# Second layer's head with thread 0 one product ahead, six unread gathers, ten more unread products, and turned halves copied by VectorE

### Which function is being tuned?

```python
x = _layernorm(x + _L0_ffn_ref(x, L0_ffn_Wg, L0_ffn_W1, L0_ffn_W2, L0_ffn_W3), axis=-1)
x = _layernorm(x + _L1_attn_ref(x, L1_attn_Wq, L1_attn_bq, L1_attn_Wk, L1_attn_bk, L1_attn_Wv, L1_attn_bv, L1_attn_Wo, L1_attn_bo), axis=-1)
# _L0_ffn_ref, for each expert e
u = jnp.einsum('bsd,dh->bsh', x, W1[e]); v = jnp.einsum('bsd,dh->bsh', x, W2[e])
h = u * jax.nn.sigmoid(u) * v
y = jnp.einsum('bsh,hd->bsd', h, W3[e])
out = out + y * weights[..., e][..., None]
# _L1_attn_ref
q = heads(x @ Wq + bq); k = heads(x @ Wk + bk); v = heads(x @ Wv + bv)
```

### Which lines change?

The head's stages are dealt out differently. TensorE's order was turn 0, turn 1, keys 0, keys 1, queries 0, queries 1, values 0, values 1; it becomes turn 0, keys 0, turn 1, queries 0, keys 1, queries 1, values 0, values 1. The order of VectorE and of ScalarE in the head comes out as it was. The unread products between the layers go from 40 to 50. The copy of the turned hidden rows of each split tile goes from ScalarE to VectorE. GpSimd issues a gather of 128 rows that nobody reads after each of the last four scatters of the first layer, and one after each of the first two stores of the second layer. One semaphore is renamed.

```diff
-IDLE_TURN, IDLE_LAYERS, IDLE_ROWS, IDLE_SCORES, IDLE_RESULT, IDLE_MIXED, IDLE_ROUTE = 4, 40, 20, 4, 12, 24, 2
+IDLE_TURN, IDLE_LAYERS, IDLE_ROWS, IDLE_SCORES, IDLE_RESULT, IDLE_MIXED, IDLE_ROUTE = 4, 50, 20, 4, 12, 24, 2
...
-TURNS_HEAD = (3, 3, 1, 1, 1, 1, 1, 1, 1, 1, 1, 1, 1, 1, 1, 1, 1, 1)
+TURNS_HEAD = (3, 2, 3, 3, 2, 1, 1, 2, 2, 3)
...
-            return 16 * (len(range(k, TILES0, XBUFS)) + sum(len(tiles_of(x, True)) for x in range(k, e + 1, XBUFS)))
+            unread = 1 + (k < 2)
+            return 16 * (len(range(k, TILES0, XBUFS)) + unread + sum(len(tiles_of(x, True)) for x in range(k, e + 1, XBUFS)))
...
# ScalarE
-            def turned_back(j):
-
-                p = j % 2
-                act.wait_ge(S("t_T"), j - WHOLE0 + 1)
-                nc.scalar.activation(slots0[p].hT.rearrange("p m t -> p (m t)"), bank(p, 0), ACT.Copy).then_inc(S("t_hT"), 1)
...
             for j in range(TILES0):
                 gate0(j)
-                if j > WHOLE0:
-                    turned_back(j - 1)
...
-            turned_back(TILES0 - 1)
             outputs0(TILES0 - 1)
...
# VectorE
+            def turned_back(j):
+
+                p = j % 2
+                dve.wait_ge(S("t_T"), j - WHOLE0 + 1)
+                dve.wait_ge(S("t_y"), j - 1)
+                v.tensor_copy(slots0[p].hT.rearrange("p m t -> p (m t)"), bank(p, 0)).then_inc(S("t_hT"), 1)
+
...
             for j in range(TILES0):
+                if j > WHOLE0:
+                    turned_back(j - 1)
                 if j + 1 < TILES0:
                     turned0(j + 1)
                 hidden0(j)
...
                     weigh(1, False)
+            turned_back(TILES0 - 1)
...
# GpSimd
+            def unread(k):
+
+                g.indirect_dma_start(x0t[k][:, :], None, sent0[:, :], bass.IndirectOffsetOnAxis(ap=idx0[:, k:k + 1], axis=0)
+                                     ).then_inc(S(f"t_in{k}"), 16)
...
                 if j + XBUFS < TILES0:
                     gather0(j + XBUFS)
+                else:
+                    unread(j % XBUFS)
             pool.wait_ge(S("c_weights"), c_loads)
+
+            def store1(p, n):
+                store(p, n, X1)
+                if n == 0:
+                    pool.wait_ge(S(f"t_in{p}"), 16 * (len(range(p, TILES0, XBUFS)) + 1))
+                    unread(p)
 
             play(head1, stages)
             for order in order1:
-                play(order, stages | {"store": lambda p, n: store(p, n, X1)})
+                play(order, stages | {"store": lambda p, n: store1(p, n)})
```

More of the change, by code:

```diff
@@ L518, in send @@
                         sp.dma_start(to[:, :, k, :], xres[:, tile:tile + NT, :]
-                                     ).then_inc(S("first_rows" if rows is early0 else f"sent{layer}"), 16)
+                                     ).then_inc(S("rows_moved" if rows is early0 else f"sent{layer}"), 16)
             fills = [sent0[PICKS:, :], sent1[PICKS:, :]] + [outs1[FILL * k:FILL * (k + 1), :] for k in range(4)]
@@ L524, in fill @@
                 sp.dma_start(rows.rearrange("(t p) d -> p t d", p=P), zeros[:, :].unsqueeze(1).broadcast_to([P, rows.shape[0] // P, D])
-                             ).then_inc(S("first_rows"), 16)
+                             ).then_inc(S("rows_moved"), 16)
             for n in range(1, PAIRS):
@@ L1407, in gather0 @@
                     pool.wait_ge(S("indexed"), 1)
-                    pool.wait_ge(S("first_rows"), 16 * (6 + 4 * (PAIRS - 1)))
+                    pool.wait_ge(S("rows_moved"), 16 * (6 + 4 * (PAIRS - 1)))
                 if j == SURE:
```

### What does the profiler show before the change?

The page is one execution under the profiler, slowest core; times in us unless marked ns, Lnnn a source line. Parts: engine busy times, 40 slices in busy tenths (PEclk is TensorE's granted clock), DMA queues, the critical chain, the costliest instruction groups (busy, mean ns, idle before and its releaser), DMA issues.

```text
span 1146.8 us, 20797 instructions
## 1 busy us (share of the span) xinstructions
PE 1000.0 (87%) x8618; PEld 714.5 (62%) x8618; DVE 611.0 (53%) x1387; ACT 430.9 (38%) x568; POOL 250.1 (22%) x276
## 2 busy tenths in 40 slices
PE   6889889889987888999997698889879987986885
PEld 3666566566665888996445474656656574753664
DVE  2653753753877463332224836757584669655433
ACT  1533533533524445555641343152415414231112
POOL 0310310310211232333321130131103012103641
PEclk9999999999999899999998999999999999997998
DMA  6014313213201961111112000200100010005526
GB/s 186 1 42 147 110 42 123 72 42 117 77 1 67 370 207 39 51 47 47 42 33 78 1 5 2 75 2 5 50 25 2 6 37 2 1 1 162 167 77 220
DMA packets 63949, 79.72 MB, mean 70 GB/s; under 512 B 12640, under 2 KB 57584, under 8 KB 62832
## 3 DMA queue, kind: packets, MB, share of 16 engines
q1 hardware_dynamic: 53392, 61.15, 16.1%
q0 software_dynamic: 5376, 14.69, 3.9%
q10 hardware_dynamic: 5088, 2.56, 0.9%
HBM read 45.35 MB, written 33.03 MB: 68 GB/s over the span
## 4 chain that ended last, share of the span: by engine, by line
PE 60%; DVE 16%; ACT 13%; issue 5%; DMA 2%; POOL 2%; another core or an unknown queue 1%; ACTq 0%; SPq 0%; DVEq 0%; POOLq 0%
PE ps L1496 8%; PE ps L1831 7%; ACT sb_arena L641 6%; DVE sb_arena L873 6%; PE ps L1632 5%; PE ps L1654 3%; PE ps L1859 3%; PE ps L1842 3%; PE ps L1702 3%; PE ps L1757 3%; DVE sb_arena L877 3%; PE ps L1540 2%; PE ps L1878 2%; PE ps L1968 2%; DVE ps L894 2%
## 5 line engine op out<-in xcount | busy, mean ns | idle before, releaser
L641 ACT ACTIVATE sb_arena<-ps 77x2048 f32<-77x2048 f32 (+1 forms) x64 | 116.1, 1884 | 25.3 <-PE ps L1586 24.1
L1496 PE MATMUL ps<-sb_arena,sb_wreg 128*128 128x256 f32 (+1 forms) x512 | 110.0, 364 | 6.0 <-issue 3.8
L1375 POOL TENSOR_TENSOR sb_arena<-sb_arena,sb_neghalf 128x2 f32<-128x2 f32 x40 | 28.7, 718 | 394.3 <-DVE sb_arena L839 394.3
L1496 PEld LDWEIGHTS ps<-sb_arena,sb_wreg 128*128 128x128 f32 (+1 forms) x512 | 89.0, 195 | 22.7 <-issue 8.3
L1831 PE MATMUL ps<-sb_arena 128*128 128x128 f32 x800 | 101.0, 281 | 2.2 <-ACT sb_arena L755 2.0
L1831 PEld LDWEIGHTS ps<-sb_arena 128*128 128x128 f32 x800 | 97.8, 197 | 4.4 <-ACT sb_arena L755 2.8
L1604 PE MATMUL ps<-sb_arena 32*77 32x256 f32 (+1 forms) x1024 | 73.3, 401 | 28.5 <-ACT sb_arena L641 15.9
L755 ACT ACTIVATE sb_arena<-sb_arena 128x1024 f32 x72 | 76.0, 1057 | 17.7 <-issue 13.9
L873 DVE TENSOR_REDUCE sb_arena<-ps 128x8 f32<-128x2048 f32 x32 | 71.1, 2284 | 3.5 <-PE ps L1560 3.5
L1604 PEld LDWEIGHTS ps<-sb_arena 32*77 32x77 f32 (+1 forms) x1024 | 41.6, 166 | 48.1 <-ACT sb_arena L641 27.1
L1445 POOL DMA_INDIRECT outs<-sb_arena,sb_idx x36 | 36.4, 1011 | 146.7 <-ACT sb_arena L739 146.7
(11 more groups left out here) (284 smaller groups left out, 1903.9 us busy)
## 6 DMA issues: line engine op xcount, KB each, us to landing
sb_arena<-in_m_w SPq DMA_DIRECT2D x8, 1536.0 KB, 10.3
sent<-sb_xres SPq DMA_DIRECT2D x32, 256.0 KB, 2.6
sb_arena<-outs SPq DMA_DIRECT2D x16, 512.0 KB, 6.0
outs<-sb_zeros SPq DMA_DIRECT2D x4, 1664.0 KB, 9.7
sent<-sb_zeros SPq DMA_DIRECT2D x2, 2560.0 KB, 13.7
sb_arena<-in_m_w SPq DMA_DIRECT2D x16, 256.0 KB
early<-sb_xres SPq DMA_DIRECT2D x12, 256.0 KB, 2.9
sb_arena<-in_xT SPq DMA_DIRECT2D x8, 256.0 KB, 3.1
```

Source lines behind the costliest of these rows:

```text
L641: nc.scalar.activation(dst, src, ACT.Exp).then_inc(S(f"h_PT{p}"), 1)
L1496: ins = mm(dst[:, m * cols:(m + 1) * cols], wt[0:rows, k, m * P:(m + 1) * P], src[0:rows, k, 0:cols], start=(k == 0), stop=(k == KC - 1))
```

### How long did it take before?

| what | value |
|---|---|
| median time of 3 executions | 1149.99 us (1148.73 to 1152.53) |
| time of the profiled execution | 1148.56 us |
| span of the profiled execution | 1146.8 us |
| TensorE (PE) busy | 1000.0 us (87%) |
| VectorE (DVE) busy | 611.0 us (53%) |
| ScalarE (ACT) busy | 430.9 us (38%) |
| GpSimd (POOL) busy | 250.1 us (22%) |
| mean granted TensorE clock | 0.976 of full speed |

### What was expected?

One chain bounds the border: last expert tile, scatter, fetch, VectorE's mixing, turn 1, TensorE's projections. Gains 1.7 + 1.4 + 0.4 = 3.5 us, with the tail 4.0, net about 3.8 us: 1146.2 us, 8 in 10 within 1142.5 to 1149.8.

### What happened to the run time?

The edit hardly moved the run time (-0.38%).

| what | before | after |
|---|---|---|
| median time | 1154.91 us (20 runs, 1148.73 to 1161.73) | 1149.49 us (20 runs, 1145.55 to 1156.22) |
| ratio after to before | | 0.9962, 95% interval 0.9946 to 0.9977 |
| time of the profiled execution | 1148.56 us | 1150.01 us |
| span, mean granted clock | 1146.8 us, 0.976 | 1148.3 us, 0.968 |

The account below looks back on a forecast made before the run.

Parts of the forecast that it names:

- The price of the gathers: At the border, the last unread gather shares DMA engines with the fetch: 0.3 us cost; second layer's two mostly off the chain.
- its way to a slower kernel: Gathers hold up the fetch and GpSimd's second-layer roots, whose shifted order costs clock later: 1154 us; chance of slower 0.09.
- 1.7 by the order: In the head, keys 0 fill TensorE's hole before turn 1, taking one projection of 1.7 us off the chain.
- 1.8 by a clock that ten more unread products hold up: In the head, holes under 2 us keep the clock up: 1.4 us gained in the projections, 0.4 us in turn 1.
- a clock that falls all the same: At the border, the case that the clock falls despite the ten more products: 2 us of gain remain.
- the last tile: Last expert tile: VectorE copies the turned rows, so ScalarE's copying of weights ends last; 0.5 us saved.
- Nothing behind the head gives the start back: After the head, scores follow directly, so the earlier start is kept in full.
- The split tiles: Inside the split tiles TensorE has no idle time, so the moved copy changes nothing there.

### Why was the prediction wrong in its reasons, though its ratio came out near?

The prediction was 1146.2 us from a median of 1149.99 us, 0.33% faster; measured were 1149.49 us against 1154.91 us, 0.38% faster by the ratio (0.9962, 0.9946 to 0.9977). The ratio nearly agrees, by an accident: the main cause of the measured gain is one that the prediction did not have.

**The main cause is the end of the program.** Six gathers that nobody reads cut GpSimd's closing drain from 9.97 to 4.82 us, and the stretch from the last mixture's first product to the end of the span from 25.6 to 20.4 us. With four of these gathers as the only change, the drain took 4.66 us and that stretch 20.3 us; with all of the change but the gathers, 9.97 and 25.6 us, at a ratio to the kernel before of 1.0009 (0.9987 to 1.0032). The copy and the gathers without the new order and the ten products were 0.29% faster (ratio 0.9971, 0.9948 to 0.9993). The two ratios with and without the gathers, 0.9962 and 1.0009, are 0.47% apart, which gives an estimate of 5.4 us for the gathers (each ratio is known to about 0.2%), near the 5.1 us of the traces.

**The price of the gathers was the step that failed.** The prediction held them for a cost only, 0.3 us of shared DMA time, and even built its way to a slower kernel on them. A cost is there, 0.3 us between the last expert copy and the second layer's first scores product (the border) with four of them in the kernel before, 0.1 us in the changed kernel, but the drain's 5.1 us were left out. The row was there to be read: in the trace of before, SyncE has nothing left to do at 1141.0 us and the span ends at 1146.8 us. The prediction looked only at the border.

**The head came out as forecast, but its parts did not.** Forecast were 3.5 us, 1.7 by the order and 1.8 by a clock that ten more unread products hold up. The border became 3.5 us shorter, from 30.1 to 26.6 us, and the clock did hold through the head. But for a clock that falls all the same the prediction left only the order's 1.7 us here. With the order as the only change it fell, and the border still became 3.2 us shorter (26.9 us): keys 0 took 3.78 us at half clock and still fitted into the hole before turn 1 (TensorE's idle time there), and the clock was back at full 0.8 us after turn 1 began, so the projections behind it ran at full clock. The ten products alone made the border no shorter (30.1 us): a hole of 4.8 us was left before turn 1, in which the clock fell.

**The gain of the head does not show in the time.** The forecast gain came from the head and the last tile alone. The kernel with all of the change but the gathers has both, and its ratio of 1.0009 (0.9987 to 1.0032) allows 1.5 us at most. With the order as the only change the ratio is 0.9983 (0.9960 to 1.0005), not told from 1. So the shorter border is shown as a stretch of a trace, and not as a faster kernel.

**"Nothing behind the head gives the start back" failed too.** In the changed kernel the clock is at half from 650.8 us on, for some 10 us, in work that ran at full clock before. The first pair of the second layer, from its first scores product to VectorE's first RECIPROCAL, takes 45.0 us for 43.4. Without the gathers it is 44.7 us, with a fall at 651.5. So 1.3 to 1.6 of the 3.5 us went back in both traces that have order and products together. What brings this fall is not shown. It need not be the full clock through the head: the kernel with the old order, VectorE's copy and the gathers also has a short fall, at 659.0 us, and a first pair of 44.4 us. All three kernels with VectorE's copy have a fall there, and none of the seven traces with ScalarE's copy has one (43.4 us in each). No run moved the copy alone.

**The last tile brought 0.1 us, not 0.5.** With VectorE copying the turned rows, TensorE waits for ScalarE's weights, as forecast; but ScalarE began them 0.59 us after its output copy instead of 0.32. From the start of the last four transposes of turned rows to the last output copy it is 4.38 us for 4.48. That compares with a trace of before in which the clock held in the last tile. In five of the seven traces with ScalarE's copy it fell there for 3.4 us, and the same distance is 5.5 to 6.0 us; in the three with VectorE's copy it did not, and the distance is 4.38 to 4.39 us. Compared with those five traces the tile is 1.1 to 1.6 us shorter, but that the moved copy keeps the clock up is not shown. The split tiles before it follow each other at 6.12 us with either copy, as forecast.

**The base was off.** The prediction started from three runs with a median of 1149.99 us; over 20 runs the kernel before has 1154.91 us. Against that, 1146.2 us would be 0.75% faster, twice what was measured. Three runs of a kernel whose single runs spread over 13 us do not fix a base to 0.3%.

**What stays open.** The three stretches that differ clearly make 3.5 - 1.6 + 5.1 = 7.0 us; the ratio gives 4.4 us, with an interval of 2.7 to 6.2. Where the rest goes is not shown: the other stretches, in which the clock's falls lie differently from trace to trace, spread over as much (69.3 to 75.9 us for the one from the second layer's first gather to the last mixture), and one trace for each kernel can't place it. Nor was it tried which transfer of the three makes the drain drop, or why it does.

### What carries over to other kernels?

Read the last microseconds of a trace too: look for what the sequencers still do once the last output has landed, for busy shares and the groups of instructions don't show a closing drain. Where GpSimd issues indirect transfers, compare the drain at a few counts before hand-tuning anything of the same size, and compare kernels by stretches between the same instructions when whole times spread by 1%. Work that has to be done anyway, moved into an engine's hole, shortened this border by 3.2 us, where ten more unread products before the hole brought nothing. But look at what follows before counting such a gain: no whole time of this study shows it.

### What did the runs show of the hardware?

GpSimd's closing drain depends on how many indirect transfers it has issued: 9.967 us at 112, 10.048 at 113, 4.658 at 116, 4.822 at 118, 5.148 at 122. The five traces with 112 agree to 1 ns and so do the two with 118; the other counts have one trace each. That is 0.08 us for each and a step of -5.6 us, as much as 69 of them.

The Trainium skill, page "DMA: Bandwidth & Descriptors", section "SWDGE vs HWDGE vs iDMA", says that GpSimd appends the descriptors of its transfers to rings in SBUF. A ring that comes round between the 113th and the 116th transfer would fit the step; no run here shows the ring.

The Trainium skill, page "VectorE: DVE Perf Modes", section "The DRAIN you can't avoid", says that the drains which the runtime puts before and after a kernel take a constant 12 ns or so on all five engines. The closing drains of this case are others: they stand on a line of the kernel, L232, one for each engine. SyncE's took 7 ns, VectorE's 0.20 us, ScalarE's 1.05, TensorE's 3.0 to 3.8 and GpSimd's 4.66 to 10.05 us.

The granted clock fell when TensorE stood idle in the hole before turn 1 (kernel with the 50 products alone: mean 0.54 from 617 to 620 us, with TensorE idle throughout), and with keys 0 run in that hole it came back sooner (kernel with the order alone: 0.50 from 618 to 621 us, 0.80 from 621 to 624, turn 1 at 621.4). In the first pair it fell in a stretch where TensorE was busy 2.58 of 5 us (changed kernel, mean 0.88 from 647 to 652 us), and not in the kernel before, where it was busy as long (1.00 from 645 to 650 us).
